# Causal attention beside a mixture of experts on one core: the query bias moved into PSUM by a matmul, and both query halves read straight from PSUM

### What is the reference?

```python
xn = layernorm(x)
q = (xn @ Wq + bq).reshape(b, h, t, dh)              # no transpose: a reshape of (t, h * dh)
k = (xn @ Wk + bk).reshape(b, t, h, dh).transpose(0, 2, 3, 1)
v = (xn @ Wv + bv).reshape(b, t, h, dh).transpose(0, 2, 1, 3)
weights = softmax(q @ k / sqrt(dh) + causal_mask)
attn = (weights @ v).transpose(0, 2, 1, 3).reshape(b, t, h * dh) @ Wo + bo
# experts: shared silu-gated MLP, plus the top 6 of 64 experts by sigmoid(xn @ w_gate),
# capacity of 128 tokens each, expert MLP 256 -> 2 x 32 -> 256, weighted sum
out = x + attn + shared + routed
```

### What was edited?

- Bias of q: instead of an addition on VectorE, one matmul per half (128 rows of bias against a picking matrix of 0 and 1, 512 columns) starts the accumulation group of the whole bank, and the 48 projection matmuls add to it. `bq_rows` (fp16) holds the high part of the scaled bias in rows 0 to 15 and the low part in rows 32 to 47, so that both sum in PSUM.
- `qf` is gone. ScalarE reads PSUM in the order of tokens and writes the high part with a stride; VectorE subtracts it from PSUM and writes the low part likewise. The bank is free for the next user when the low part is written (`q_low`), not when `qf` is.
- The biases are loaded as rows of 128 values (four DMAs on the SyncE queue, ahead of the weights) and turned by one transpose on TensorE, instead of element by element in three DMAs on the ScalarE queue.
- In units with routing, gates and shared-down matmuls come before `project_k(i + 1, 1)` on TensorE, and their readers on ScalarE and VectorE come before the k half. ScalarE and VectorE take the query halves earlier, `top_indices` and `choose` come after them, and two small GpSimd additions move one block later.
- `yscale` is made by a `tensor_scalar` with an accumulator output instead of a `tensor_tensor` with a broadcast operand.

```diff
+            sp.wait_ge(bias_zero, 1)
+            for n, b in enumerate((bq, bq, bk, bv)):
+                sp.dma_start(bias_rows[32 * n:32 * n + H, :], b.rearrange("(m d) -> m d", d=D)).then_inc(bias_in, 16)
...
+            pool.memset(bias_rows[:], 0.0).then_inc(bias_zero, 1)
+            pool.memset(bq_rows[:], 0.0).then_inc(bq_step, 1)
...
-                        if odd_part(i) >= 0 and j in (1, 2, 3):
-                            add_chosen(odd_part(i), j - 1)
+                        if odd_part(i) >= 0 and j == 2:
+                            add_chosen(odd_part(i), 0)
+                        if odd_part(i) >= 0 and j == 3:
+                            add_chosen(odd_part(i), 1)
+                            add_chosen(odd_part(i), 2)
...
+            pe.wait_ge(bias_in, 64)
+            pe.transpose(ps_o[:, 0:P], bias_rows[:], ident[:]).then_inc(bias_done, 1)
...
+                if i == 0 and half == 0:
+                    pe.wait_ge(bq_step, 3)
+                    pe.wait_ge(bias_taken, 2)
+                pe.matmul(ps_t[:, half, :].rearrange("p (m t) -> p m t", t=TPH), bq_rows[:],
+                          bq_pick[:, half * (H // 2):(half + 1) * (H // 2)].unsqueeze(2).to_broadcast([P, H // 2, TPH]),
+                          start=True, stop=False)
                 for m in range(half * (H // 2), (half + 1) * (H // 2)):
                     col = m % (H // 2) * TPH
                     for n, (a, c) in enumerate(PASSES):
                         for k in range(KC):
                             mm = pe.matmul(ps_t[:, half, col:col + TPH], wq[:, a, k, m * D:(m + 1) * D],
-                                           xT[:, c, k, h * TPH:(h + 1) * TPH], start=(n + k == 0), stop=(n + k == 3))
+                                           xT[:, c, k, h * TPH:(h + 1) * TPH], start=False, stop=(n + k == 3 and m % (H // 2) == H // 2 - 1))
...
-                    pe.wait_ge(q_full, 2 * i + half + 1)
+                    pe.wait_ge(q_low, 2 * i + half + 1)
...
-                    pe.wait_ge(q_full, 2 * i + half + 3)
+                    pe.wait_ge(q_low, 2 * i + half + 3)
...
-                    pe.wait_ge(q_full, 2 * i + 4)
+                    pe.wait_ge(q_low, 2 * i + 4)
...
+                if j == 0:
+                    pe.wait_ge(q_low, 2 * i + 2)
                 if j % 4 == 0:
-                    pe.wait_ge(q_low, 2 * i + j // 4 + 1)
...
-                    if more:
-                        project_k(i + 1, 1)
                     if even_part(i) >= 0:
                         gates(i, even_part(i))
                     if odd_part(i) >= 0:
                         shared_down(i, odd_part(i))
+                    if more:
+                        project_k(i + 1, 1)
...
-            act.dma_start(bqT[:], bq.rearrange("(m d) -> d m", d=D)).then_inc(bias_in, 16)
-            act.dma_start(bkT[:], bk.rearrange("(m d) -> d m", d=D)).then_inc(bias_in, 16)
-            act.dma_start(bvT[:], bv.rearrange("(m d) -> d m", d=D)).then_inc(bias_in, 16)
...
+            def head_order(dst, half):
+                return dst.rearrange("p (t m) -> p t m", m=H)[:, :, half * (H // 2):(half + 1) * (H // 2)]
+
             def high_q(i, half):
-                act.wait_ge(q_full, 2 * i + 2)
-                cols = slice(half * 512, (half + 1) * 512)
-                nc.scalar.copy(qT[:, i % 2, 0, cols], qf[:, cols]).then_inc(q_high, 1)
+                act.wait_ge(q_done, 2 * i + half + 1)
+                nc.scalar.copy(head_order(qT[:, i % 2, 0, :], half),
+                               ps_t[:, half, :].rearrange("p (m t) -> p t m", m=H // 2)).then_inc(q_high, 1)
...
-                    high_k(i, 1)
                     if odd_part(i) >= 0:
                         copy_gates(odd_part(i))
+                    high_k(i, 1)
...
+                    elif more:
+                        high_q(i + 1, 0)
                     high_probs(i, 1)
+                    if more and not swap:
+                        high_q(i + 1, 1)
                     softmax_exp(i, 2)
                     if i == 0:
                         high_weights(3)
                     if old:
                         high_o(i - 1, 2)
-                    if more and not swap:
-                        high_q(i + 1, 0)
                     high_probs(i, 2)
                     softmax_exp(i, 3)
                     if not swap:
                         high_v(i, 0)
                         high_v(i, 1)
-                        if more:
-                            high_q(i + 1, 1)
+                    else:
+                        high_q(i + 1, 0)
                     high_probs(i, 3)
+                    if swap:
+                        high_q(i + 1, 1)
                     softmax_exp(i, 4)
-                    if swap:
-                        high_q(i + 1, 0)
                     if old:
                         high_o(i - 1, 3)
-                    if swap:
-                        high_q(i + 1, 1)
...
-                    wstep(V.tensor_scalar(bqT[:], bqT[:], scales[:, 0:1], None, ALU.mult))
+                    dve.wait_ge(bq_step, 1)
+                    V.tensor_scalar(bq_rows[0:64, :], bias_rows[0:64, :], scales[0:64, 0:1], None, ALU.mult).then_inc(bq_step, 1)
+                    dve.wait_ge(bq_step, 2)
+                    V.scalar_tensor_tensor(bq_rows[32:64, :], bias_rows[32:64, :], scales[32:64, 0:1], bq_rows[32:64, :],
+                                           ALU.mult, ALU.subtract).then_inc(bq_step, 1)
...
-            dve.wait_ge(bias_in, 48)
-            V.tensor_copy(bvB[:], bvT[:].unsqueeze(2).to_broadcast([P, H, P])).then_inc(bias_ready, 1)
-            V.tensor_reduce(biasmax[:, 0:1], bqT[:], AX.X, ALU.max, apply_absolute_value=True).then_inc(wmax_step, 1)
+            dve.wait_ge(bias_done, 1)
+            V.tensor_copy(bvB[:], ps_o[:, 96:96 + H].unsqueeze(2).to_broadcast([P, H, P])).then_inc(bias_ready, 1)
+            V.tensor_copy(bkT[:], ps_o[:, 64:64 + H]).then_inc(bias_taken, 1)
+            V.tensor_tensor(bq_pick[:], ident[:, 0:H], ident[:, 32:32 + H], ALU.add).then_inc(bias_taken, 1)
+            dve.wait_ge(bias_taken, 2)
+            V.tensor_reduce(biasmax[:, 0:1], ps_o[:, 0:H], AX.X, ALU.max, apply_absolute_value=True).then_inc(wmax_step, 1)
...
-            def full_q(i, half):
-                dve.wait_ge(q_done, 2 * i + half + 1)
-                if i:
-                    dve.wait_ge(q_high, 2 * i)
-                    dve.wait_ge(q_low, 2 * i)
-                slots = slice(half * (H // 2), (half + 1) * (H // 2))
-                V.tensor_tensor(qf[:].rearrange("p (t m) -> p m t", m=H)[:, slots, :],
-                                ps_t[:, half, :].rearrange("p (m t) -> p m t", m=H // 2),
-                                bqT[:, slots].unsqueeze(2).to_broadcast([P, H // 2, TPH]), ALU.add).then_inc(q_full, 1)
+            def head_order(dst, half):
+                return dst.rearrange("p (t m) -> p t m", m=H)[:, :, half * (H // 2):(half + 1) * (H // 2)]
 
             def low_q(i, half):
                 dve.wait_ge(q_high, 2 * i + half + 1)
-                cols = slice(half * 512, (half + 1) * 512)
-                V.tensor_tensor(qT[:, i % 2, 1, cols], qf[:, cols], qT[:, i % 2, 0, cols], ALU.subtract).then_inc(q_low, 1)
+                V.tensor_tensor(head_order(qT[:, i % 2, 1, :], half), ps_t[:, half, :].rearrange("p (m t) -> p t m", m=H // 2),
+                                head_order(qT[:, i % 2, 0, :], half), ALU.subtract).then_inc(q_low, 1)
...
-                V.tensor_tensor(yscale[:], rinv[:], out_scale[:].to_broadcast([P, TB]), ALU.mult).then_inc(r_step, 1)
+                V.tensor_scalar(yscale[:], rinv[:], out_scale[:], None, ALU.mult, ALU.min, accum_out=yleast[:]).then_inc(r_step, 1)
...
-                full_q(i0, 0)
-                full_q(i0, 1)
                 low_q(i0, 0)
+                low_q(i0, 1)
...
                     block_max(i, 0)
-                    low_q(i, 1)
                     mix_at(0)
-                    low_k(i, 1)
                     if odd >= 0:
                         take_logits(odd)
                     if late >= 0:
                         add_shared(late, NC * (i - 1))
+                    low_k(i, 1)
                     if old:
                         invert_sums(i - 1)
                     mix_at(1)
@@ -1375,15 +1394,15 @@
                         slot_indices(late)
                     if i0 == 0 and i < TB:
                         later_stats(i)
-                    if odd >= 0:
-                        top_indices(odd)
-                        choose(odd)
                     if swap:
                         low_v(i, 0)
                         low_v(i, 1)
                     elif more:
-                        full_q(i + 1, 0)
-                        full_q(i + 1, 1)
+                        low_q(i + 1, 0)
+                        low_q(i + 1, 1)
+                    if odd >= 0:
+                        top_indices(odd)
```

(21 more changed lines are left out.)

### What did one profiled run look like?

One profiled execution on the slowest core, in us unless ns is written; L12 is line 12 of the kernel. 1 busy time (PEld: TensorE's weight loads), 2 busy tenths in 40 slices (PEclk: granted clock), 3 DMA queues, 4 the chain that ended last, 5 costly groups with the idle time before them and its releaser, 6 DMA issues. The chain is left out here.

```text
span 1926.9 us, 49610 instructions
## 1 busy us (share of the span) xinstructions
PE 1666.5 (86%) x19088; PEld 1296.6 (67%) x19088; DVE 1536.8 (80%) x3189; ACT 1083.2 (56%) x2347; POOL 1154.6 (60%) x1004
## 2 busy tenths in 40 slices
PE   1589989999899999999876789998998989999996
PEld 1466777777667777777655767766676776677674
DVE  4888878888788888888854458988988898988885
ACT  0556566666566666656552236655665655566564
POOL 0156667777677777777660027666666666766653
PEclk8799999999999999999997589999999999999999
DMA  9266656565655555545557648777878778777865
GB/s 346 95 136 118 120 114 123 122 114 104 124 90 95 92 99 99 93 87 94 118 95 201 193 112 140 124 133 132 144 129 142 130 143 135 130 123 127 149 119 103
DMA packets 692723, 245.04 MB, mean 127 GB/s; under 512 B 643584, under 2 KB 680785, under 8 KB 691600
## 3 DMA queue, kind: packets, MB, share of 16 engines
q1 hardware_dynamic: 657344, 197.80, 56.1%
q0 software_dynamic: 18432, 33.64, 7.1%
q10 hardware_dynamic: 16720, 10.51, 1.9%
HBM read 57.11 MB, written 50.46 MB: 56 GB/s over the span
## 5 line engine op out<-in xcount | busy, mean ns | idle before, releaser
L476 POOL TENSOR_TENSOR prob<-prob 128x128 f16<-128x128 f32 (+7 forms) x512 | 662.5, 1297 | 626.9 <-ACT prob L856 620.2
L849 ACT ACTIVATE prob<-prob,nmax 128x128 f32<-128x128 f32 (+7 forms) x512 | 397.0, 775 | 644.3 <-DVE prob L1291 631.5
L687 PE MATMUL ps_s<-kT,qT 128*128 128x512 f16 (+3 forms) x2304 | 457.6, 326 | 7.3 <-DVE prob L1291 3.6
L702 PE MATMUL ps_o<-probT,vh 128*128 128x256 f16 (+1 forms) x3840 | 425.3, 264 | 6.5 <-DMA probT<-prob 5.8
L1291 DVE TENSOR_SCALAR_CACHE_REDUCE prob<-ps_s,neg_scale 128x128 f32<-128x128 f32 (+7 forms) x512 | 409.8, 808 | 2.9 <-PE ps_s L689 2.0
L702 PEld LDWEIGHTS ps_o<-probT,vh 128*128 128x128 f16 x3840 | 367.4, 99 | 50.7 <-issue 7.5
L856 ACT CAST prob<-prob 128x128 f16<-128x128 f32 (+7 forms) x512 | 341.5, 667 | 2.2
L687 PEld LDWEIGHTS ps_s<-kT,qT 128*128 128x128 f16 x2304 | 199.5, 98 | 147.0 <-issue 13.1
L716 PE MATMUL ps_y<-wo,oT 128*128 128x256 f16 x1536 | 210.8, 273 | 85.6 <-DVE oT L1306 58.5
L579 PE MATMUL ps_t<-xT,wq 128*128 128x64 f16 x6144 | 202.5, 195 | 61.8 <-DVE z L1193 22.9
L579 PEld LDWEIGHTS ps_t<-xT,wq 128*128 128x128 f16 x6144 | 193.3, 99 | 73.5 <-issue 33.2
(11 more groups left out here) (173 smaller groups left out, 1759.4 us busy)
## 6 DMA issues: line engine op xcount, KB each, us to landing
dispatched<-zeros SPq DMA_DIRECT2D x16, 512.0 KB, 14.8
probT<-prob SPq DMA_TRANSPOSE x512
ex<-dispatched SPq DMA_DIRECT2D x16, 512.0 KB, 4.5
expert_out<-eo ACTq DMA_DIRECT2D x16, 512.0 KB, 4.0
eup<-in_L_ffn_w_up_dram SPq DMA_DIRECT2D x64, 64.0 KB, 2.1
dispatched<-xn,slot_idx POOLq DMA_INDIRECT x192
xn_columns<-xnth SPq DMA_DIRECT2D x24, 128.0 KB
got<-expert_out,slot_idx POOLq DMA_INDIRECT x192
```

The costliest lines, as they stand in the source:

```text
L476: pool.tensor_tensor(low_cols(j), prob_cols(j).rearrange("p (r k) -> p r k", k=P), high_cols(j), ALU.subtract).then_inc(p_low, 1)
L687: pe.matmul(s_cols(j, lo, hi), qT[:, u, a, j * P:(j + 1) * P], kT[:, u, c, lo:hi], start=(n == 0), stop=(n == 2 and hi < w))
L702: mm = pe.matmul(ps_o[:, lo:2 * P], vh[:, u, a, r * D:(r + 1) * D], probT[:, PT_AT[c] + 2 * r + s, lo:], start=(r + n == 0), stop=(r == 2 ...
L849: nc.scalar.activation(prob_cols(j), prob_cols(j), ACT.Exp, bias=nmax[:, j:j + 1], scale=-1.0, accum_out=rsum[:, i % 2, j:j + 1]).then_inc ...
```

### How fast was the old version?

| what | value |
|---|---|
| median of 3 runs | 1931.96 us (1929.65 to 1937.21) |
| profiled execution | 1928.67 us, its span 1926.9 us |
| granted TensorE clock, mean | 0.964 |
| TensorE matmul busy | 1666.5 us, 86% |
| VectorE busy | 1536.8 us, 80% |
| ScalarE busy | 1083.2 us, 56% |
| GpSimd busy | 1154.6 us, 60% |
| 70 to 960 us (units with routing) | TensorE 810.4 of 890 us busy, VectorE 724.4 |
| 1080 to 1900 us (units with mixing) | TensorE 731.5 of 820 us busy, VectorE 701.3 |

### What did the forecast say?

The prediction took TensorE to bound the routing units, TensorE and VectorE by turns the mixing units. Sum: 1932 - 55 (mixing) - 40 (routing) - 5 (start) + 31 (bias matmuls) = 1863 us, range 1832 to 1898 us.

### What happened to the run time?

Faster: a run takes 2.3% less time than it did.

The changed kernel takes 1889.83 us (median of 4, 1887.07 to 1892.47) against 1932.9 us: ratio 0.9774, 95% interval 0.9753 to 0.9795, 43 us faster. Its profiled execution has a span of 1888.0 us at a mean granted clock of 0.966 (before: 1926.9 us at 0.964), so the clock does not explain the difference. These two executions, from which the traces come, differ by 38.9 us, 4 us less than the medians.

A forecast was written before the change was run, and what follows sets the result against it.

The forecast's parts named there:

- That `yscale` mattered: VectorE's mixing stage, ahead of additions TensorE waits for: 2027 ns would fall to an estimated 0.25 us without the broadcast operand.
- The split of the mixing gain: Mixing units: about 3.8 us a unit off VectorE, 2.05 us from `qf`, removing about 55 us of TensorE's 68.6 us waits.
- VectorE's low part of q: Query path on VectorE: the low half would stay near 1 us, now read from PSUM with strides.
- The gain with routing: Routing units: gates and their readers moved earlier would gain about 40 us of TensorE's 44.5 us waits before the query projection.
- about 6 us of other matmuls between q and v: TensorE: about 6 us of other matmuls before the bank's next user, set against q's bank being held longer.
- The bias matmul: TensorE, already 90% busy: 128 added matmuls of 512 columns at 243 ns each would cost 31 us.
- The start: Start of the kernel: loading the biases as rows may give some 5 us.

### Why the total came into the range and most of its terms were wrong

The forecast was 1863 us, in a range of 1832 to 1898 us; measured were 1889.8 us against 1932.9 us. The main cause of the 43 us is one line that was meant as a detail. `yscale`, an operation on VectorE that multiplied two SBUF operands of eight values a row once in each of the 64 units (a unit is one head of one batch), is now a `tensor_scalar` with one tensor operand. In the kernel before with only this line changed, the time is 1891.6 us, 41.5 us less; in the changed kernel with only this line put back it is 1931.8 us, a ratio of 0.9996 to the kernel before. All else cancels out: the biases loaded as rows give 24 us when made alone, and the new order of the query path takes about as much away. Against the kernel before with the new `yscale` alone, the changed kernel comes 15.7 us earlier to unit 0, but takes 8 us more with routing (34 units) and 9.6 us more with mixing (30 units). If single effects add up, 1932.9 - 41.5 - 23.7 = 1867.7 us was to be had; the changed kernel lies 22 us above that. The two alone in one kernel were not run.

**That `yscale` mattered was right.** The forecast saw that an operation of eight values took 2027 ns right in front of the additions that TensorE waits for, and that a short form would free them. It did not see why. In the trace before, `yscale` ends when the GpSimd subtraction that was running at its start ends: 45 of 64 began during one and took 1.89 us on average, the other 19 took 0.17 us. The new form takes 0.22 us at the same offset into the same GpSimd operation. The Trainium skill, "SBUF — State Buffer", section "SBUF: two separate sides", describes this: a VectorE operation with two SBUF inputs and a GpSimd operation that reads SBUF share a port pair under an exclusive lock, and whichever starts second waits for the whole of the first. The trace agrees: in the median, the two ends lie 0.03 us apart. The new form has one tensor operand fewer and an accumulator output more. The two were not tried apart, but a reciprocal of eight values with one operand and no accumulator took 0.19 us during a GpSimd operation as outside of one.

**The split of the mixing gain was wrong.** The forecast put 3.8 us a unit off VectorE, 2 us of them from the query passes, and 55 us of waits gone for both. TensorE's waits in front of the output projection, for `resid` and `oT`, went from 68.6 to 29.5 us, 39 us, and the stretch from 747.7 to 714.6 us. With the new `yscale` alone a mixing unit takes 23.99 us instead of 25.86; with the new query path too it takes 24.60. So in this order the removed passes gave nothing, though VectorE's low part of q fell from 968 to 691 ns where the forecast had left it near 1 us; the new path took 0.6 us a unit. The failed step is to count busy time taken off an engine as gain without asking whether that time delays anybody. VectorE dropped from 80% to 71% of the span, but in exchange its low part of q waits for ScalarE's high part (44.7 us between 1080 and 1860 us), and the next row maximum, on which softmax and all behind it hang, stands in line behind it: 3.66 us from the second to the third maximum instead of 2.53. With that maximum moved ahead of q and of one addition the unit takes 23.87 us and the kernel 1877.7 us, although TensorE's clock then fell to 1.2 GHz behind a 2.06 us wait in 8 of the routing units.

**The gain with routing was wrong in sign.** The forecast was 40 us from gates that leave their banks earlier. The wait in front of the q projection did fall, from 44.5 to 9.1 us, but the stretch of 34 units grew by 11 us, from 888.4 to 899.5 us. With the gates put back behind the second half of the k projection, and all else as changed, the kernel took 1892.4 us against 1889.8: TensorE waited 35.2 us against 33.2 us between 350 and 900 us, with other names. The failed step takes the last wait of a chain for its cause. Two engines exchange data at each step here; where one wait is taken away, TensorE runs up against the next. What the stretch hung on was the order on VectorE: the slot indices of the routing, two operations on what GpSimd picked, wait 3.2 us for it in front of the low parts of q, and since v may now start only after those, it lost 1.5 us in every second unit. With the slot indices behind q the kernel took 1871.2 us, and the stretch with routing 882.6 us against 888.4 before the change: 6 us gained, where 40 us were forecast. The forecast had also said that about 6 us of other matmuls between q and v would cover the longer hold of the bank. The trace before does not have them: from q's last matmul to the first of v it is 3.5 to 3.9 us in most routing units, and with mixing 5.4 us, a wait of 1.7 us included. In the changed kernel it is 3.9 us (q ends at 617.6 us, v could start at 621.5), and VectorE spent 3.2 us of the time waiting for something else.

**The bias matmul was overpriced.** 128 times 243 ns, 31 us on an engine that is 90% busy, was the term. With the matmuls left out of the changed kernel it took 1894.4 us, no less than with them. With mixing, one of the two matmuls of a unit fills a gap of 0.27 us between the halves, which is there without it too, and the other adds 0.22 us ahead of a wait that shrinks by as much, from 1.28 to 1.07 us. With routing both add 0.22 us, and two waits behind them shrink by 0.23 and 0.29 us. The failed step is the price: it took the engine's busy time for time of the kernel, where a wait stood behind the added work in each unit and gave it back.

**The start was undersized, 5 us against 24 us.** The first q projection begins at 41.3 us instead of 61.1. Three loads of the biases, value by value, held ScalarE's queue to 20.0 us, so VectorE waited 10.6 us for the square root of the layer norm, and another 10.9 us for the last of them to land. Both waits stand in the trace before, one after the other, 21.5 us in all; the forecast put 5 us there without reading them. Of what the rows alone give, the changed kernel keeps 15.7 us at the start of `yscale` in unit 0, where the kernel before with the rows alone has 19.6 us.

The errors are of both signs: the missed gain with mixing and routing (about 22 and 51 us) against the saved price of the matmul and the start (31 and 11 us). They cancel in part: a gain of 69 us was forecast and 43 us were measured, and that the total lies in the range, 8 us below its upper end, is luck and no proof of the terms. What the 3.9 us between 19.6 and 15.7 us in the first unit are was not followed up.

### What carries over to other kernels?

Look for operations whose mean time is far above what their size asks for, and see in the timeline what ends when they end: here eight values cost 2 us, and one line gave as much as the whole change. Before busy time taken from an engine is counted, find which operation behind it comes earlier by that, and whether the new form waits for another engine in that place. Put operations that wait for a slow third engine behind those that release a bank, and read the start of the trace on its own, where two waits in a row add up in full.

### What did the runs show of the hardware?

- A VectorE operation with two SBUF operands took 0.17 us or up to 2.10 us, depending on whether a GpSimd tensor operation was running at its start; in the form with a single tensor operand and an accumulator output it took 0.21 to 0.22 us in all 64 cases. A reciprocal of the same size with one operand took 0.18 to 0.20 us, during a GpSimd operation or not. The addition of the experts' rows, with two SBUF tensors, took 0.69 us on average when begun during one and 0.49 us otherwise; the addition of `ps_y` to `resid`, with one of its two in PSUM, took 0.47 to 0.49 us in all 512 cases, 147 of them begun during one.
- The same holds for the low part of q: from SBUF it took 0.68 to 1.83 us, 1.18 us on average when begun during a GpSimd tensor operation; with one operand in PSUM it takes 0.67 to 0.69 us in all 128 cases, 24 of them begun during one, though it reads PSUM with steps of 64 elements and writes in runs of eight. Without such strides and undisturbed, from SBUF, it had taken 0.68 us.
- The float32 pass that wrote `qf` with steps of 16 elements took 1.02 us for 512 values, against 0.69 us for the fp16 passes of the same size from PSUM. Which of the type, the step and the broadcast bias makes it slower was not tried.
- Three loads of 2048 single float32 values kept ScalarE's queue busy for 19 us (0.51, 7.94 and 10.66 us).
- In the order with the row maximum ahead of q, TensorE waited 2.06 us for a bank in the odd routing units, and in 8 of 11 its granted clock fell from 1.0 to 0.5 right behind the wait; with waits of 1.49 us, in the changed kernel, it fell in none of the units 8 to 29.
